# Attention: queries and keys split as rows and turned by transposing DMA, with a second bank for queries

## What was changed

The transposes on TensorE of queries and keys are gone. ScalarE copies the scaled queries (and keys) from SBUF to the float16 high part as rows, VectorE subtracts to get the low part, and SyncE issues transposing DMAs: two for a unit's queries (64 rows each), one for a tile's keys. The queries are split one iteration after their projection (TURN 1, before 2), keys in the iteration after theirs (KEYS 1, before 2). Queries of odd units are projected into the bank that held the transposes; key and value projections have the other bank alone. The transposed queries have two buffers.

```diff
-PROJ, TURN, SCORE, SPLIT, CTX, OUTP, GATE = 0, 2, 3, 4, 6, 7, 7
+PROJ, TURN, SCORE, SPLIT, CTX, OUTP, GATE = 0, 1, 3, 4, 6, 7, 7
 NORM = 1
-KEYS, VALUES = 2, 3
+KEYS, VALUES = 1, 3
...
+        q_banks = (proj_b[0], turn_b)
...
TensorE, steps:
-                        e.wait_ge(q_lo, u.n + 1)
+                        e.wait_ge(q_turn[u.par], turned(u) * 2)
...
-                        e.wait_ge(q_ready, u.n + 1)
-                        for h in range(G):
-                            mm = e.transpose(turn_b[:, h * P:(h + 1) * P], m1[:, u.g, h * DH:(h + 1) * DH], k.ident[:, :])
-                        mm.then_inc(q_turn, 1)
...
-                        if u.g == 2:
-                            e.wait_ge(k_rot, u.tile + 1)
-                        elif u.g == 3:
+                        if not (isinstance(u.n, int) and u.n < 2):
                             e.wait_ge(q_rot, u.n - 1)
-                        elif not (isinstance(u.n, int) and u.n == 0):
-                            e.wait_ge(q_rot, u.n)
-                        project(e, u, k.wq, slice(u.g * QW, (u.g + 1) * QW), proj_b[1 if u.g == 2 else 0]).then_inc(q_proj, 1)
+                        project(e, u, k.wq, slice(u.g * QW, (u.g + 1) * QW), q_banks[u.par]).then_inc(q_proj, 1)
...
-                        for h in range(HKV):
-                            mm = e.transpose(score_banks[(l - SPLIT) % 2][:, h * P:(h + 1) * P], km1[:, h * DH:(h + 1) * DH], k.ident[:, :])
-                        mm.then_inc(k_turn, 1)
...
ScalarE, called where the copies from the transposes' banks stood:
+                def query_hi(u):
+                    if u:
+                        s.wait_ge(q_ready, u.n + 1)
+                        if not (isinstance(u.n, int) and u.n < 2):
+                            s.wait_ge(q_turn[u.par], turned(u) * 2 - 32)
+                        nc.scalar.activation(qrow[:, u.par, HI], m1[:, u.g], ACT.Copy).then_inc(q_hi, 1)
+                def key_hi(t):
+                    if t:
+                        s.wait_ge(k_ready, t.tile + 1)
+                        if not (isinstance(t.tile, int) and t.tile == 0):
+                            s.wait_ge(k_turn[1 - t.b], (t.j - 1 + t.b) * 16 + 16)
+                        nc.scalar.activation(krow[:, HI], km1[:, :], ACT.Copy).then_inc(k_hi, 1)
...
VectorE, called where the subtractions from those banks stood:
+                def query_lo(u):
+                    if u:
+                        v.wait_ge(q_hi, u.n + 1)
+                        nc.vector.tensor_tensor(qrow[:, u.par, LO], m1[:, u.g], qrow[:, u.par, HI], ALU.subtract).then_inc(q_lo, 1)
...
SyncE:
+                def turn_queries(n):
+                    u = Unit(n // UNITS, n % UNITS // HKV, n % HKV, n % 2)
+                    sp.wait_ge(q_lo, n + 1)
+                    if n >= 2:
+                        sp.wait_ge(scored, n - 1)
+                    for w in range(2):
+                        sp.dma_start(qT[u.par][:, w].rearrange("p s h q -> p (s h) q"), qrow[w * BLK:(w + 1) * BLK, u.par].rearrange("p s c -> p (s c)"),
+                                     transpose=True).then_inc(q_turn[u.par], 16)
+                def turn_keys(j, b):
+                    sp.wait_ge(k_lo, j * B + b + 1)
+                    sp.dma_start(kslots[:, slot(b, j), :, :, BLK:BLK + P].rearrange("p s l h c -> p (s l h) c"), krow.rearrange("p s c -> p (s c)"),
+                                 transpose=True).then_inc(k_turn[b], 16)
...
                 for at in range(TPB * UNITS + SPLIT):
+                    if TURN <= at < TPB * UNITS + TURN:
+                        turn_queries(at - TURN)
+                    if at % HKV == KEYS and at < TPB * UNITS:
+                        turn_keys(at // UNITS, at % UNITS // HKV)
                     if at >= SPLIT:
                         turn(at - SPLIT)
```

More of the change, by code:

```diff
@@ L590, in attention_block @@
         kss = sbuf(ctx, nc, "kss", [P, G], F32)
-        qT = sbuf(ctx, nc, "qT", [P, 2, 2, G, BLK], F16)
+        qT_even = sbuf(ctx, nc, "qT", [P, 2, 2, G, BLK], F16)
+        qT = (qT_even[:, :, :, :, :], k.hdnT[:, 1, 4:6, :].rearrange("p w (s h q) -> p w s h q", s=2, q=BLK))
+        qrow = k.hdnT[:, 1, 0:4, :].rearrange("p (a s) c -> p a s c", s=2)
+        krow = k.hdnT[:, 0, 4:6, :]
         nmax = sbuf(ctx, nc, "nmax", [P, HKV, 4], F32)
@@ L603, in attention_block @@
         score_banks = (k.score_b, score1_b)
+        q_banks = (proj_b[0], turn_b)
         ln = k.ln1
         ln.banks = proj_b
-        turn_view = turn_b[:, :].rearrange("p (h w q) -> p w h q", w=2, q=BLK)
         ctx_view = ctx_b[:, :].rearrange("p (w h q) -> p h w q", w=2, q=BLK)
@@ L614, in attention_block @@
         q_log, k_log, q_scale, k_scale = (sem(s) for s in ("q_log", "k_log", "q_scale", "k_scale"))
-        q_turn, k_turn, q_hi, k_hi, v_hi, q_lo, k_lo, v_lo = (
-            sem(s) for s in ("q_turn", "k_turn", "q_hi", "k_hi", "v_hi", "q_lo", "k_lo", "v_lo"))
+        q_hi, k_hi, v_hi, q_lo, k_lo, v_lo = (
+            sem(s) for s in ("q_hi", "k_hi", "v_hi", "q_lo", "k_lo", "v_lo"))
         scored, maxed, exped, recip, normed, p_hi, p_lo = (
             sem(s) for s in ("scored", "maxed", "exped", "recip", "normed", "p_hi", "p_lo"))
-        p_turn = [sem(f"p_turn{i}") for i in range(2)]
+        p_turn, q_turn, k_turn = ([sem(f"{x}_turn{i}") for i in range(2)] for x in "pqk")
         down_done, fo_done, g0_done, table_set = (sem(s) for s in ("down_done", "fo_done", "g0_done", "table_set"))
@@ L708, in steps @@
                     if u:
-                        e.wait_ge(q_lo, u.n + 1)
+                        e.wait_ge(q_turn[u.par], turned(u) * 2)
                         if u.g == 0:
-                            e.wait_ge(k_lo, u.tile + 1)
+                            e.wait_ge(k_turn[u.b], u.j * 16 + 16)
                             if not (isinstance(u.j, int) and u.j == 0):
@@ L716, in steps @@
                             e.wait_ge(exped, u.n - 1)
-                        if l % HKV == KEYS + 1 and part != "last":
-                            e.wait_ge(k_lo, j * B + (l // HKV + 1))
                         sb = score_banks[u.par]
@@ L728, in steps @@
                                     mm = e.matmul(sb[:, (2 * w + r) * P:(2 * w + r + 1) * P],
-                                                  qT[:, qs, w, 2 * r:2 * r + 2].rearrange("p h q -> p (h q)"), kslots[:, slot(u.b, u.j), ks, u.g, w * BLK:w * BLK + P].rearrange("p s c -> p (s c)"),
+                                                  qT[u.par][:, w, qs, 2 * r:2 * r + 2].rearrange("p h q -> p (h q)"), kslots[:, slot(u.b, u.j), ks, u.g, w * BLK:w * BLK + P].rearrange("p s c -> p (s c)"),
                                                   start=False, stop=(w == 1 and r == 1 and i == 2), skip_group_check=True)
                         mm.then_inc(scored, 1)
-                    u = unit(j, l, TURN, part)
-                    if u:
-                        e.wait_ge(q_ready, u.n + 1)
-                        for h in range(G):
-                            mm = e.transpose(turn_b[:, h * P:(h + 1) * P], m1[:, u.g, h * DH:(h + 1) * DH], k.ident[:, :])
-                        mm.then_inc(q_turn, 1)
                     u = unit(j, l, PROJ, part)
                     if u:
-                        if u.g == 2:
-                            e.wait_ge(k_rot, u.tile + 1)
-                        elif u.g == 3:
+                        if not (isinstance(u.n, int) and u.n < 2):
                             e.wait_ge(q_rot, u.n - 1)
-                        elif not (isinstance(u.n, int) and u.n == 0):
-                            e.wait_ge(q_rot, u.n)
-                        project(e, u, k.wq, slice(u.g * QW, (u.g + 1) * QW), proj_b[1 if u.g == 2 else 0]).then_inc(q_proj, 1)
[L749 to L754, removed]
-                        for h in range(HKV):
-                            mm = e.transpose(score_banks[(l - SPLIT) % 2][:, h * P:(h + 1) * P], km1[:, h * DH:(h + 1) * DH], k.ident[:, :])
-                        mm.then_inc(k_turn, 1)
+                        project(e, u, k.wq, slice(u.g * QW, (u.g + 1) * QW), q_banks[u.par]).then_inc(q_proj, 1)
                     t = own(j, l, 0, part)
@@ L765, in steps @@
                     if t:
-                        e.wait_ge(q_rot, t.tile * HKV + 3)
+                        e.wait_ge(k_rot, t.tile + 1)
                         project(e, t, k.wkv, slice(HKV * DH, 2 * HKV * DH), proj_b[1]).then_inc(v_proj, 1)
@@ L805, in steps @@
                         nc.scalar.activation(cT[:, HI], ctx_view, ACT.Copy).then_inc(c_hi, 1)
[L806 to L810, removed]
+                    if not (part == "first" and l == 1):
+                        query_hi(unit(j, l, TURN, part))
                     u = unit(j, l, PROJ, part)
@@ L814, in steps @@
                         s.wait_ge(q_proj, u.n + 1)
-                        bk = proj_b[1 if u.g == 2 else 0]
+                        bk = q_banks[u.par]
                         for h in range(G):
```

(18 more changed lines are left out.)

## The program it belongs to

```python
H, Hkv, Dh = 16, 4, 128
q = _rms_norm((x @ Wq.T).reshape(B, T, H, Dh).transpose(0, 2, 1, 3), qn_w)
k = _rms_norm((x @ Wk.T).reshape(B, T, Hkv, Dh).transpose(0, 2, 1, 3), kn_w)
q = (q * cos + _rotate_half(q) * sin) * Dh ** (-0.5)
k = k * cos + _rotate_half(k) * sin
scores = jnp.einsum('bhgtd,bhkd->bhgtk', q.reshape(B, Hkv, G, T, Dh), k)
scores = jnp.where((dist >= 0) & (dist <= 64), scores, -inf)   # dist = row - column
att = softmax(scores)
ctx = jnp.einsum('bhgtk,bhkd->bhgtd', att, v)
return ctx.transpose(...).reshape(B, T, H * Dh) @ Wo.T
```

## Where the time went without the edit

| | kernel before |
|---|---|
| median of three runs | 626.58 us |
| the profiled execution's own time | 628.12 us |
| its span in the trace | 626.3 us |
| TensorE (PE) busy | 566.2 us, 90% |
| ScalarE (ACT) busy | 461.7 us, 74% |
| VectorE (DVE) busy | 424.2 us, 68% |
| GpSimd (POOL) busy | 369.3 us, 59% |
| from 300 to 486 us, within the attention: PE / DVE / ACT / POOL busy | 172.44 / 128.41 / 162.23 / 162.30 us of 186 |
| mean busy share of the DMA engines in that stretch | 0.32 |

### Its profile

One profiled execution on the slowest core, in us unless ns is written; L12 is line 12 of the kernel. 1 busy time (PEld: TensorE's weight loads), 2 busy tenths in 40 slices (PEclk: granted clock), 3 DMA queues, 4 the chain that ended last, 5 costly groups with the idle time before them and its releaser, 6 DMA issues. The chain is left out here.

```text
span 626.3 us, 13190 instructions
## 1 busy us (share of the span) xinstructions
PE 566.2 (90%) x4160; PEld 374.8 (60%) x4160; DVE 424.2 (68%) x856; ACT 461.7 (74%) x1733; POOL 369.3 (59%) x361
## 2 busy tenths in 40 slices
PE   8979999788899899899899899899898699898985
PEld 3454665556676676676676676676676546464544
DVE  7837745466666666676676776776766567979595
ACT  3737544798898898898888888888888446665644
POOL 3311100578898898898898898898898410011132
PEclk9999999999999999999999999999999899999989
DMA  9996632013244233233233233233233230020203
GB/s 294 219 188 88 68 38 30 9 36 76 52 60 76 50 59 76 50 59 75 50 62 72 50 66 68 50 70 65 50 65 70 51 109 2 2 35 0 35 2 67
DMA packets 96206, 41.39 MB, mean 66 GB/s; under 512 B 83888, under 2 KB 91056, under 8 KB 96048
## 3 DMA queue, kind: packets, MB, share of 16 engines
q1 hardware_dynamic: 91664, 31.05, 23.4%
q0 software_dynamic: 4512, 9.96, 11.2%
HBM read 22.91 MB, written 3.67 MB: 42 GB/s over the span
## 5 line engine op out<-in xcount | busy, mean ns | idle before, releaser
L687 PE MATMUL outb<-wo,cT 128*128 128x256 f16 x768 | 95.5, 275 | 11.0 <-DVE cT L909 10.9
L1026 POOL TENSOR_TENSOR m<-m,l1xn 128x512 f32<-128x512 f32 x64 | 81.4, 1272 | 33.0 <-DVE l1xn L898 33.0
L687 PEld LDWEIGHTS outb<-wo,cT 128*128 128x128 f16 x768 | 74.0, 98 | 33.7 <-DVE cT L909 18.9
L672 PE MATMUL proj<-wq,xnT 128*128 128x512 f16 x384 | 93.4, 379 | 0.7 <-PEq L286 0.6
L817 ACT ACTIVATE sq<-proj 128x128 bf16<-128x128 f32 x256 | 67.4, 278 | 32.9 <-PE proj L672 31.9
L1040 POOL TENSOR_TENSOR hdnT<-pr,hdnT 128x512 f16<-128x512 f32 x64 | 74.2, 1160 | 18.5 <-ACT hdnT L825 17.7
L1050 POOL TENSOR_TENSOR pr<-pr,rden 128x512 f32<-128x512 f32 x64 | 66.8, 1043 | 2.0 <-DVE rden L939 2.0
L1032 POOL TENSOR_TENSOR m<-m,ss 128x512 f32<-128x512 f32 x64 | 66.8, 1043 | 0.4
L894 DVE TENSOR_TENSOR m<-proj,rope 128x512 f32<-128x512 f32 x64 | 43.8, 685 | 24.3 <-ACT sq L817 24.3
L672 PEld LDWEIGHTS proj<-wq,xnT 128*128 (+1 forms) x384 | 37.4, 98 | 32.5 <-issue 0.8
L909 DVE TENSOR_TENSOR cT<-ctxb,cT 128x512 f16<-128x512 f32 x64 | 43.7, 683 | 14.4 <-ACT cT L805 14.4
(11 more groups left out here) (180 smaller groups left out, 1286.7 us busy)
## 6 DMA issues: line engine op xcount, KB each, us to landing
vwin<-vown SPq DMA_DIRECT2D x32, 128.0 KB, 2.6
x_sb<-in_x SPq DMA_DIRECT2D x4, 512.0 KB, 7.4
wq<-in_wq POOLq DMA_DIRECT2D x4, 512.0 KB, 9.5
wo<-in_wo POOLq DMA_DIRECT2D x4, 512.0 KB, 11.1
wf<-in_wf POOLq DMA_DIRECT2D x4, 512.0 KB, 9.8
kT<-kT SPq DMA_DIRECT2D x14, 128.0 KB, 2.8
x<-x_sb SPq DMA_DIRECT2D x3, 512.0 KB, 5.3
x<-y POOLq DMA_DIRECT2D x6, 256.0 KB, 4.7
```

Source lines behind the costliest of these rows:

```text
L672: mm = e.matmul(bk[:, :], k.xnT[:, xs, kd, tokens(u)], w[:, ws, kd, cols], start=(kd == 0 and i == 0), stop=(kd == KD - 1 and i == 2))
L687: mm = e.matmul(out_b[u.b][:, 0:D], cT[:, cs, h].rearrange("p w q -> p (w q)"), k.wo[:, ws, u.g * G + h, :], start=(u.g == 0 and h == 0 an ...
L1026: nc.gpsimd.tensor_tensor(first, first, second, ALU.add).then_inc(chain, 1)
```

## Expected

The prediction took a new loop, ScalarE's queries' copy waiting for GpSimd's scaling before the next squares, to bound the attention: 1.6 to 1.7 us more per unit times 64, about 105 us, giving 731 us, range 690 to 765 us.

## Timing with the edit

New time over old: 1.1575, so slower.

The median is 726.26 us (723.65 to 727.15, four runs) against 626.86 us of the kernel before: a ratio of 1.1575, 95% interval 1.152 to 1.163. The profiled execution took 725.71 us, its span is 723.9 us. Where executions of one kernel lie more than 1.5% apart, its fastest are compared. The difference lies in the attention. Its stretch in the windows shows it, first of the kernel before, then of the changed one: the stretch, its length, then busy us and instructions of PE, PEld, DVE, ACT and POOL, the granted clock, the DMA share and GB/s.

What follows compares the result with a forecast made beforehand.

Steps and rivals of the forecast that it cites:

- A plain unit cannot take less than about 6.9 us: Attention, units without key splitting: squares to scaling 6.1 us, queries' copy 0.65 us, plus handovers, before the next squares.
- In every fourth unit the keys' copy and subtraction stand ahead of the rotation: Attention, units that also split keys: this work comes before the rotation and adds an estimated 1.3 to 1.8 us.
- In another unit the keys' squares delay the scaling a little: Attention, one other unit in four: the keys' squares make GpSimd's scaling a little later; no size of its own given.
- 7.3 to 7.4 us on average: Attention, mean time per unit: 1.6 to 1.7 us more than before, times 64 units, about 105 us.
- The transposing DMAs have nearly two iterations: Attention, SyncE's transfers of queries and keys: nearly two iterations until they are needed, so no wait expected.
- TensorE gets slack: Attention, TensorE: a second bank removes the projection's wait, and about 0.6 us of transposes per unit go.
- The way to the other side: Attention: earlier scaling fits the loop into the old period, TensorE's saving shows, about 590 us; faster by over 1%: 0.05.

## Looking back

### Why the prediction was right

The measured outcome has one main cause: the changed order closes a loop through three engines, ScalarE, VectorE and GpSimd. ScalarE copies a unit's scaled queries ahead of the next unit's squares, and the copy waits for GpSimd's scaling, the last link of the chain squares, rotation, add, product of the probabilities, scaling. ScalarE stood 127.6 us in that wait in the profiled execution, while its other waits fell from 45.6 to 16.0 us: 98 us more in all, the 99 us that the kernel lost. Two runs show that it is the cause. With only the order of scaling and product swapped on GpSimd, so that a plain unit took 5.96 us and not 6.78, the kernel fell from 726.26 to 689.85 us. With the queries' and keys' transposing DMAs replaced by transfers of one row from the third unit on, it stayed at 723.67 us.

Point by point:

- *A plain unit cannot take less than about 6.9 us.* Right to 0.1 us: 6.78 us from squares to squares, every step beginning where the one before ended, but for 0.3 us.
- *In every fourth unit the keys' copy and subtraction stand ahead of the rotation, 1.3 to 1.8 us more.* The mechanism was right and the size too small: that unit took 8.82 us, 2.04 more than a plain one. Left out were ScalarE's 0.46 us of waiting for the keys' scaling and the subtraction's 0.89 us, where a plain VectorE instruction of that size takes 0.69.
- *In another unit the keys' squares delay the scaling a little.* They don't: the unit that holds them took 6.78 us, from 403.00 to 409.78. The two misses offset each other.
- *7.3 to 7.4 us on average, 1.6 to 1.7 us more than before, 105 us more in all.* The new period was right: three plain units and one with keys make (3 x 6.78 + 8.82) / 4 = 7.29 us, and the 60 units from the fourth to the last took 7.27 us each. The old period was mis-sized: these 60 units took 5.81 us each before, and not 5.7, which came from counting 21 units in a window of 120 us. So the loop costs 1.46 us per unit, about 93 us for 64. About 5 us of the measured 99 are one wait at the start that the sum had at nothing. The errors partly offset each other, and that the forecast of 731 us lies 5 us from the measured time is in part luck.
- *The transposing DMAs have nearly two iterations, so no wait is expected there.* Right but for the start: there TensorE waited 9.7 us for the first transposed keys, where it had waited 3.9 us for the first keys before, and the third unit's scaling was followed by the next after 11.27 us instead of 6.29. Behind the start the small transfers changed nothing. But the room hung on the copies' place early in the iteration: with the copies at the end of the iteration and the probabilities' transfer first in SyncE's list the kernel took 671.17 us, and 643.98 us with small transfers on top, so there the same transfers cost 27 us.
- *TensorE gets slack from the removed wait for a bank and 0.6 us of transposes per unit.* The wait went (30.9 to 4.7 us), but busy time did not fall: TensorE was busy for 343 us in the attention, 337 before, with 320 transposes fewer in the program. The output product's matmuls, for one, took 300 ns on average and not 275. The granted clock in that stretch fell from 1.00, the level of 2.4 GHz throughout, to a mean of 0.92 between this level and 1.2 GHz, while TensorE waited in most units: ahead of the output product it waited 60.6 us for VectorE in all, 10.9 before. Since ScalarE waited only 6.5 us for TensorE in the whole attention, this cost nothing that the runs show.
- *The way to the other side, about 590 us, if the scaling came earlier because GpSimd no longer queued behind a late rotation.* GpSimd's queueing is only 0.3 us of the loop's 6.78 (the split that ends ahead of the add); without it the loop would be about 6.5 us by these durations, and the old period was 5.81. Even with the copies and subtractions at the end of the iteration, the probabilities' transfer first and small transfers, the kernel was at 643.98 us, above the 628.36 us that the kernel before took beside it.

### What to carry to other kernels

When an engine's list is reordered, follow for each moved instruction what it waits for and what stands behind it in the same list: if the waited-for result depends on the instruction just behind it one iteration earlier, the sum of that chain is the least that the period can be, whatever the engines' busy shares say. Durations from the old trace gave that sum here to a few per cent (6.9 us, measured 6.78). Take the old period from a long run of units, not from a count in a short window. And a transfer queue with one list is such an engine too: with the copies late, a probabilities' transfer began 5.8 us after its data were ready, behind a queries' transfer that waited.

### What the runs showed of the hardware

VectorE's subtraction with both inputs in SBUF and GpSimd's instructions hold each other up. In the kernel with late copies and the probabilities' transfer first, instructions of the timeline overlap in pairs:

```profile
404.74 1.16 DVE L896 TENSOR_TENSOR hdnT<-m,hdnT 128x512 f16<-128x512 f32 x1 [0.77 <-ACT hdnT L787]
...
405.31 1.49 POOL L1061 TENSOR_TENSOR pr<-pr,rden 128x512 f32<-128x512 f32 x1
...
405.82 1.52 DVE L902 TENSOR_TENSOR hdnT<-km,hdnT 128x512 f16<-128x512 f32 x1
...
406.76 1.48 POOL L1043 TENSOR_TENSOR m<-m,ss 128x512 f32<-128x512 f32 x1
...
411.15 0.69 DVE L896 TENSOR_TENSOR hdnT<-m,hdnT 128x512 f16<-128x512 f32 x1 [0.24 <-ACT hdnT L787]
411.19 1.55 POOL L1061 TENSOR_TENSOR pr<-pr,rden 128x512 f32<-128x512 f32 x1
```

The same instructions take 0.69 us (VectorE) and 1.04 us (GpSimd) where nothing that began earlier overlaps them. Each is longer by nearly the time in which it lay beside the one begun earlier: the subtraction from 405.82 lies for 0.98 us beside the product that ends at 406.80, and is 0.83 us longer. All five subtractions of the keys between 300 and 420 us are like it, at 1.52 us on average. The one that begins first keeps its time: the subtraction from 411.15 took 0.69 us, and the product begun 0.04 us behind it 0.51 us more than alone. The subtraction of the kernel before read its first input from PSUM and took 0.68 us on average. In the changed kernel as submitted the loop keeps most of these pairs apart, and the subtraction of the queries took 0.76 us on average there.

The Trainium skill, page "SBUF — State Buffer", section "Who interferes with whom", says that a VectorE instruction with two SBUF inputs contends with a GpSimd instruction that reads SBUF, and that the order of issue decides which of them blocks. The overlaps above agree, with 0.83 us of delay for 0.98 us of overlap.

Order in SyncE's list was worth 77 us with the copies late (748.13 us, the fastest execution, to 671.17), through a wait and not through the time to issue: SyncE stood 46.1 of 120 us in the wait of the queries' transfers, with a probabilities' transfer ready behind it for part of it. The Trainium skill, page "DMA: Bandwidth & Descriptors", section "Issuing engines are not separate DMA queues", says that issuing from several engines saves only the sequencer's time to start a transfer, usually a small one. No run here issued these transfers from a second engine.
